# Moving three small VectorE steps and one pair of TensorE steps in the last stage of a graph and expert kernel

## The diff under test

Two halves of `finish` and `graph_weight` go to one place in the next round, and the last round's TensorE steps are reordered.

```diff
@@ TensorE, the end of the last stage
             looped4(pe, 4, GROUPS, stage_c(True, True, True))
-            straight4(GROUPS, GROUPS + 1, stage_c(False, True, True))
-            straight4(GROUPS + 1, GROUPS + 2, stage_c(False, False, True))
+            last, before = At4(GROUPS // 4, 0, -1), At4(GROUPS // 4, 0, -2)
+            spread_gate(before)
+            n3_transposes(last)
+            graph_logits(last)
+            graph_expert(before, 0)
+            graph_expert(before, 1)
+            spread_gate(last)
+            graph_expert(last, 0)
+            graph_expert(last, 1)
@@ VectorE, stage_c
                     if cur:
                         add_bias(g, 0)
+                    if prev2:
+                        graph_weight(gpp)
                     if prev3:
+                        finish(g3, 0)
                         finish(g3, 1)
                     if nxt:
                         add_x2(g1, 0)
@@
                     if prev:
                         graph_pick(gp)
-                    if prev2:
-                        finish(gpp, 0)
                     if cur:
                         add_bias(g, 2, (1,))
                         add_x3(g, 1)
                         stats_x3(g, 1)
-                    if prev:
-                        graph_weight(gp)
                 return body
```

## The program it belongs to

```python
x = x + _L0_gnn_ref(_layernorm(x), adj, nodemask, Wqk, Wv)         # x is (128 graphs, 64 nodes, 256)
x = x + _L0_ffn_ref(_layernorm(x), wg, bg, w1, w3, w2)             # 8 experts, top 2 of a token
x = x + _L1_gnn_ref(_layernorm(x), adj, W1, b1, W2, b2, W3, b3)    # three graph layers
x = x + _L1_ffn_ref(_layernorm(x), Wg, bg, We, be)                 # 16 experts, one for a whole graph

def _L1_gnn_ref(batch_graph, adj, W1, b1, W2, b2, W3, b3):
    def _gcn_layer(x, adj, W, b):
        support = jnp.einsum('bnf,fh->bnh', x, W)
        return jnp.einsum('bnm,bmh->bnh', adj, support) + b
    x = jax.nn.relu(_gcn_layer(batch_graph, adj, W1, b1))
    x = jax.nn.relu(_gcn_layer(x, adj, W2, b2))
    return _gcn_layer(x, adj, W3, b3)

def _L1_ffn_ref(x, Wg, bg, We, be):
    scores = jax.nn.softmax(jnp.mean(x, axis=1) @ Wg + bg, axis=-1)
    idx = jnp.argmax(scores, axis=-1)
    gate = jnp.take_along_axis(scores, idx[:, None], axis=-1)
    y = jnp.einsum('bsd,bdo->bso', x, We[idx]) + be[idx][:, None, :]
    return gate[:, :, None] * y
```

## Baseline

| what | value |
|---|---|
| median of three runs (lowest to highest) | 1368.28 us (1365.64 to 1370.04) |
| profiled execution, its own time / its span | 1366.67 us / 1364.9 us |
| granted TensorE clock, mean over the span | 0.959 of full |
| stretch 1185 to 1208 us (one round): PE / DVE / ACT / POOL busy | 21.97 / 17.98 / 11.36 / 11.51 us of 23.00 |
| the same stretch: clock, DMA share, GB/s | 1.00, 0.73, 208 |
| stretch 1323 to 1365 us (the end): PE busy, clock | 17.91 of 42.00 us, 0.65 |
| one `graph_pick` of the last group, first to last step | 1338.63 to 1340.23 us |
| SyncE's issue of the bias rows of group 14, then its store | 1332.99 to 1338.04, then 1338.09 to 1338.68 us |
| idle time of TensorE ended by a ReLU, 1001 to 1315 us | 16.7 us in 14 waits, longest 4.9 |

### Profiler output for the unedited kernel

How to read it: one execution, slowest core, us unless ns; L and a number is a source line. 1 busy time by engine, 2 the same in 40 slices (tenths; PEclk the granted TensorE clock), 3 DMA queues, 4 the chain that set the end, 5 groups by cost and what they waited for, 6 DMA issues and landing times.

```text
span 1364.9 us, 28473 instructions
## 1 busy us (share of the span) xinstructions
PE 1225.4 (90%) x7190; PEld 1033.3 (76%) x7191; DVE 798.8 (59%) x2154; ACT 534.3 (39%) x1148; POOL 566.9 (42%) x712
## 2 busy tenths in 40 slices
PE   7988885987899969999999999995999998999974
PEld 6766664876788858888888888884877777777762
DVE  2898868667634433444444444443577786778762
ACT  4666654432223312333333333331455444454531
POOL 3556785464466475123203302005445454453310
PEclk9999987998999989999999999998999999999996
DMA  9667664455566567334324423113258776677745
GB/s 296 197 195 239 207 212 158 142 168 165 150 200 218 174 193 214 94 106 146 101 99 149 130 77 93 54 54 97 87 163 206 211 221 192 190 216 204 202 125 168
DMA packets 172361, 222.37 MB, mean 163 GB/s; under 512 B 34176, under 2 KB 131200, under 8 KB 172288
## 3 DMA queue, kind: packets, MB, share of 16 engines
q1 hardware_dynamic: 133632, 129.29, 31.6%
q0 software_dynamic: 38656, 92.30, 22.3%
HBM read 159.00 MB, written 62.52 MB: 162 GB/s over the span
## 4 chain that ended last, share of the span: by engine, by line
PE 49%; DVE 6%; issue 3%; POOL 1%; DMA 1%; ACT 1%; SPq 1%; DVEq 0%; POOLq 0%
PE bank L1129 26%; PE bank L1220 9%; PE bank L1206 5%; PE bank L1258 4%; PE bank L1153 3%; DVE work L1781 2%; PE bank L1121 1%; PE bank L1232 1%; POOL work L757 1%; DVE st L1796 1%; DVE work L1788 1%; ACT xg L950 1%; DVE w_lo L1856 1%; DVE w_lo L1862 1%; DMA work<-xs_dram 0%
## 5 line engine op out<-in xcount | busy, mean ns | idle before, releaser
L886 ACT ACTIVATE hsT_hi<-bank 128x512 fp32r<-128x512 f32 x135 | 80.8, 598 | 378.5 <-PE bank L1153 378.5
L1697 DVE TENSOR_TENSOR work<-bank,work 128x512 f32<-128x512 f32 x135 | 93.3, 691 | 174.6 <-PE bank L1129 87.0
L1220 PE MATMUL bank<-gw_sb,work 128*128 128x256 f32 x768 | 185.1, 388 | 0.0
L1129 PE MATMUL bank<-w_hi,xsT_hi 128*128 x540 | 182.1, 419 | 0.0
L1129 PE MATMUL bank<-w_lo,xsT_hi 128*128 x540 | 170.4, 397 | 0.0
L1129 PE MATMUL bank<-w_hi,xsT_lo 128*128 x540 | 168.0, 393 | 0.0
L1220 PEld LDWEIGHTS bank<-gw_sb,work 128*128 128x128 f32 x768 | 140.6, 191 | 17.3 <-ACT work L945 0.2
L669 POOL DMA_DIRECT2D w_hi<-in_w x48 | 35.7, 760 | 273.5 <-PE bank L1129 273.4
L757 POOL DMA_INDIRECT work<-ys_dram,slot_now x128 | 126.6, 989 | 49.4 <-issue 36.0
L645 POOL DMA_INDIRECT xs_dram<-xg,slot_now x128 | 126.8, 990 | 38.5 <-issue 33.1
L1690 DVE TENSOR_TENSOR hsT_lo<-bank,hsT_hi 128x512 fp32r<-128x512 f32 x135 | 93.4, 692 | 75.0 <-ACT hsT_hi L886 73.9
(11 more groups left out here) (187 smaller groups left out, 2288.6 us busy)
## 6 DMA issues: line engine op xcount, KB each, us to landing
work<-in_we SPq DMA_DIRECT2D x128, 256.0 KB, 2.9
work<-in_w POOLq DMA_DIRECT2D x48, 512.0 KB, 4.4
w_hi<-in_w POOLq DMA_DIRECT2D x48, 512.0 KB, 5.4
work<-xs_dram SPq DMA_DIRECT2D x135, 128.0 KB, 2.1
ys_dram<-work SPq DMA_DIRECT2D x135, 128.0 KB
work<-in_x SPq DMA_DIRECT2D x16, 512.0 KB, 6.6
x_dram<-work SPq DMA_DIRECT2D x16, 512.0 KB, 3.1
n_dram<-work SPq DMA_DIRECT2D x16, 512.0 KB, 4.0
```

What stands on the lines that cost most here:

```text
L886: act.activation(hsT_hi[:, i.slot], bank[0][:, :], ACT.Copy).then_inc(hsT_hi_ready, 1)
L1129: mm = pe.matmul(to, a[:, k * P:(k + 1) * P], w[:, ds(w_columns + k * n, n)], start=(a is hi and w is w_hi and k == 0), stop=(a is lo and ...
L1220: mm = pe.matmul(bank[2 + pair][:, j * D:(j + 1) * D], hT[:, 2 * pair + j, k], gw_sb[:, layer, k], start=(k == 0), stop=(k == KD - 1))
L1697: dve.tensor_tensor(h_sb[:, i.slot], bank[4 + i.slot][:, :], g_sb[:, i.slot], ALU.mult).then_inc(h_done, 1)
```

## Expected

It took TensorE, busy 22 of 23 us of a last-stage round, as the bound. Longer rounds +12.5 us, two special rounds -1.5 and the end -3 gave +8 us: 1376 us, between 1366 and 1384.

## Measured

New time over old: 1.0074, so slower.

| | before | changed |
|---|---|---|
| median (lowest to highest), 7 runs each | 1366.50 us (1365.20 to 1370.04) | 1378.34 us (1371.83 to 1380.76) |
| ratio to before | | 1.0074, 95% interval 1.0057 to 1.0091 |
| profiled execution, its time / its span | 1366.67 / 1364.9 us | 1379.32 / 1377.5 us |

The change makes the kernel slower by 0.74%, about 11.8 us. The two spans differ by 12.6 us. On VectorE two steps change place, the first half of `finish` and `graph_weight`; the second half of `finish` stays where it was.

The account below looks back on a forecast made before the run.

Parts of the forecast that it names:

- The early gain: In front of the second layer, TensorE waits less for the first ReLU and gains about 0.7 us a round.
- The chain behind the biases: Second layer's bias slips from 1174.46 to near 1176.2 us, third layer's first matmul from 1178.08 to about 1179.1.
- The gate's weight: On VectorE, 0.6 us of work leaves the path before the first biases and delays the second layer's bias.
- The size of a round: Each last-stage round gets 1.1 us longer, in 11 to 12 rounds: +12.5 us.
- Round 8 and the round without a next group: The round held by VectorE's own issue (4.9 us wait) and the one lacking a next group return about 1.5 us.
- The end: At the kernel's end, last pick about 4 us earlier, last expert loads near 1338.4 instead of 1341.22: -3 us.

## Looking back

### Why the prediction was right, and where its sum missed

The forecast was 1376 us, slower; 1378.34 us was measured. The main cause of the slowdown is the first half of the final sum (1.5 us on VectorE), which now stands between the first layer's biases and the second layer's. With that half alone put back where it was, and everything else of the change kept, the kernel took 1359.5 us: 19 us less than the changed one and 0.65% under the kernel before. What counts is not that half by itself, but all that VectorE has to do in that space. A round below is named by its group, 0 to 15, and a plain round is one of the alike ones at full clock (6, 7, 10, 11). With TensorE's new order in each, it took 23.1 us with neither step moved on VectorE, 22.7 with the gate's weight alone, 23.7 with the half sum alone, and 24.4 with both: the half sum costs 0.6 us a round by itself and 1.7 us beside the weight.

- *The early gain.* The prediction said that the first biases were held by VectorE's own work and that TensorE would gain 0.7 us in front of the second layer. The wait for the first ReLU fell from 1.1 to 0.6 us in a plain round. Right in kind, 0.2 us too large for a plain round: the forecast read it from round 9, where the wait was 1.27 us.
- *The chain behind the biases.* It said that the second layer's bias, which VectorE reaches only after the gate's weight, both halves of the final sum and the sum of expert outputs, would come late, and with it ScalarE's ReLU and then its normalisation, for which the transposes wait. It put the third layer's first matmul at 11.1 us after the first layer's matmuls (1179.1 less 1168.0), against 10.1. The trace shows 11.1 in round 10, with the bias 8.2 us after those matmuls, as the forecast had it (1176.2 less 1168.0). In front of the transposes there are waits of 0.7 and 0.9 us that were not there before. The forecast had only the second, for the normalisation; the first is for VectorE's copy of the gate, behind the same late bias, and as it ends earlier it does not set the time. The mechanism is shown once more: with the second half of the sum of expert outputs (1.7 us) moved behind the second layer's biases, and the whole change kept, the waits vanish, a round takes 22.6 us instead of 24.4, and the kernel 1360.0 us.
- *The gate's weight.* The prediction counted it as 0.6 us in the chain. With it alone put back at the end of a round, a round was 0.7 us shorter than in the changed kernel, and the kernel took 1369.8 us. Right in size. As the sum's move had made room at the round's end, the weight would have cost nothing there.
- *The size of a round.* Forecast +1.1 us, measured +1.3 us in the plain rounds 6, 7, 10 and 11 (from about 23.08 to 24.37). The missing 0.2 us is that of the early gain: in a plain round of the kernel before, the third layer began 9.9 us after the first layer's matmuls (1214.37 to 1224.23), not 10.1.
- *Round 8 and the round without a next group.* Forecast -1.5 us for the two together, measured -2.6. Round 8 gave 2.2 us back: VectorE's wait at the turn of its loop, which stands in that round, is still there (4.17 us before, 3.77 us after), but VectorE has less to do ahead of it and comes to it earlier. Its first bias followed the matmuls by 3.5 us before (1139.51 to 1142.98) and by 1.2 us after (1148.48 to 1149.64). Round 15, up to the last step of its expert pick, gave 0.5 us (22.88 to 22.42). The wait before:

```profile
1142.98 1.29 DVE L1781 TENSOR_TENSOR work<-bank,gb_sb 128x512 f32<-128x512 f32 x2 [4.17 <-issue]
```

- *The end.* Forecast -3 us, measured -2.0: from the pick in round 15 to the end of the span it is 39.0 us against 41.0. The last pick, for group 15, did come 4.0 us earlier after the start of round 15, as forecast (33.6 us against 37.6). With TensorE's new order alone, VectorE as before, the stretch from the last round's start to the end was 62.3 us against 63.9, so 1.6 us come from that order. The times can't resolve that: this kernel took 1366.95 us beside 1367.99 for the kernel before. The forecast let the last loads start right behind SyncE's store of the group before; in the changed kernel they start 1.5 us after that store was begun (1352.70 to 1354.24).
- *What the sum left out.* It had no term for TensorE's clock. In two of the changed kernel's rounds, 4 and 9, the granted clock fell to 0.50 behind the new waits in front of the transposes, and they took 26.3 and 26.1 us where plain rounds took 24.4: together 3.6 us in the profiled execution. Of these, 3.2 us are longer matmul time (23.9 and 23.8 us busy against 22.2). In the kernel before, only round 8, behind a wait of 4.9 us, shows this among rounds 3 to 14 (mean clock 0.94); round 8 of the changed kernel shows it too, behind a wait of 2.57 us. The Trainium skill, in "TensorE: Matmul & The Clock Gate", section "What's actually happening", says that this clock has two states, 1.2 and 2.4 GHz, and that the idle one follows low activity of the engine. The rows agree on the two levels, with 0.50 and 1.00; of the nine other rounds with such waits none left 1.00. Without what rounds 4 and 9 lost, the sum's 8 us would stand against about 9 us in the spans (12.6 - 3.6). That the forecast time came within 2.3 us of the median is in part luck: it started from 1368.28 us for the kernel before, where seven runs have a median of 1366.50. These 1.8 us hid about half of the 3.8 us by which the sum (+8) fell short of the measured difference (+11.8).

Only one execution of the changed kernel has a trace. How many rounds of the others lost the clock, and whether that makes its runs scatter over 9 us, stays open; their mean granted clock over the whole span does not tell, as 1377.56 us went with 0.966 and 1371.83 us with 0.964.

### What to carry to other kernels

When a step is moved out of the way of one wait, ask what the next deadline behind its new place is, and add up everything that the engine does between the two; here 2.1 us of steps came in between two bias additions, only 0.4 us of which an earlier start gave back, and each round became 1.3 us longer. A part of a change can be worth opposite amounts, depending on what stands beside it, so time the parts one by one and together: here the gate's weight gained behind the biases with the sum in its old place (1359.5 us, against 1367.0 with neither moved), and lost with the sum beside it (1378.3 us, against 1369.8 with the weight at the round's end). At the very end of the kernel the gain was capped by the queue that issues the last transfers: with TensorE's new order alone, and with the whole change, the last loads began 1.5 us after the start of the store of the group before.

### What the runs showed of the hardware

- In front of its transposes TensorE waited twice in eleven of the changed kernel's rounds 3 to 14. In two of them, with 0.96 and 0.86 us (round 4) and 0.90 and 0.86 us (round 9), the 1.2 GHz level followed. In the nine others, with 0.2 to 0.9 us and then 0.9 us, it did not, round 5 among them with 0.89 and 0.86. In round 9 the 16 matmuls behind the waits took 3.49 us instead of 1.95. With the gate's weight put back at the end of a round, only the wait for the normalisation was left (0.4 to 0.9 us), and its rounds 3 to 14 other than the eighth took 23.2 to 23.8 us, with none like these.
- VectorE stood idle for 3.0 to 4.5 us in front of its first bias after the turn of its loop, in all six kernels, whatever the order inside the loop. In five of them (4.17, 3.77, 3.10, 3.76 and 4.54 us) no releaser is shown; with the second half of the sum of expert outputs moved, 3.03 us are put down to TensorE. The Trainium skill, in "Runtime: NRT & Kernel Launch", section "Instruction fetch mechanics", says that a taken branch to code outside the current window forces a fetch of it before the engine goes on. The trace agrees in place and bears no proof of the cause. The changed kernel's wait:

```profile
1149.64 1.29 DVE L1788 TENSOR_TENSOR work<-bank,gb_sb 128x512 f32<-128x512 f32 x2 [3.77 <-issue]
```
